# An expert network moved from three reduced-precision products to one fp32 product, with its first bias as a product with ones

## What was changed

The weights stay float32 and are loaded straight into their place after the attention of layer 0; the splitting is gone. Each product of `up` and `down` is one fp32 product. Ahead of each product of `up`, a product of a one-partition row of the bias with a row of ones writes the bias into the same accumulation. Two chunks share a bank of 512 columns, and one Gelu without a bias takes both. The subtractions for low parts are gone, and the running value is kept in two buffers in turn.

```diff
 EXTRA = [(0.16, ("rows", 0)), (0.20, ("rows", 1)), (0.24, ("spread",)), (0.25, ("final", 0))]
-def with_weights(plan):
-
-    out = []
-    for x in plan:
-        out.append(x)
-        if x[0] == "nm":
-            out.append(("conv", x[1]))
-            if x[1] == E1 - 1:
-                out.append(("reload",))
-    return out
-
-
 def build(nc, io, out):
...
         over = ExitStack()
-        HMH, HML = (over.enter_context(nc.sbuf_tensor(n, [P, 2 * FC, OWN], F32R)) for n in ("HMH", "HML"))
-        HMF = over.enter_context(nc.sbuf_tensor("HMF", [P, FC, OWN], F32))
-        CTH, CTL = (over.enter_context(nc.sbuf_tensor(n, [P, OWN], F32R)) for n in ("CTH", "CTL"))
+        W1 = over.enter_context(nc.sbuf_tensor("W1", [P, E1, F1], F32))
+        W2 = over.enter_context(nc.sbuf_tensor("W2", [P, E1, FC, D], F32))
+        HID = over.enter_context(nc.sbuf_tensor("HID", [P, 2 * FC, OWN], F32))
         CWB = over.enter_context(nc.sbuf_tensor("CWB", [P, E1, OWN], F32))
...
         sb("FIRST_PLACE", [P, 4 * 2048])
-        over = ExitStack()
-        PROD = over.enter_context(nc.sbuf_tensor("PROD", [P, 4, 2048], F32))
-        over.close()
-        over = ExitStack()
-        W1H, W1L = (over.enter_context(nc.sbuf_tensor(n, [P, E1, F1], F32R)) for n in ("W1H", "W1L"))
-        W2H, W2L = (over.enter_context(nc.sbuf_tensor(n, [P, E1, FC, D], F32R)) for n in ("W2H", "W2L"))
-        over.close()
-        sb("SECOND_PLACE", [P, 4 * 2048])
+        PROD = sb("PROD", [P, 4, 2048])
+        B1R = PROD[0:1, 0, :].rearrange("p (e f) -> p e f", e=E1)
         over = ExitStack()
...
             return ring[0:H if x == "s" else P, i % 4, 0:w]
-        def weight_parts(n):
-
-            e = n % E1
-            hi, lo = (W1H[:, e, :], W1L[:, e, :]) if n < E1 else (W2H[:, e, :, :], W2L[:, e, :, :])
-            if n >= E1:
-                hi, lo = hi.rearrange("p c d -> p (c d)"), lo.rearrange("p c d -> p (c d)")
-            return WRAW[:, F1 * e:F1 * e + F1], hi, lo
+        def cur(x):
+            return CURS[:, x % 2, :]
         block = ctx.enter_context(nc.Block())
...
                 for x in plans[l]:
-                    if x[0] == "reload":
-
-                        sp.wait_ge(s["w_split"], E1)
-                        load(WRAW[:, :], io["w2"], "raw_loaded")
                     if l == 0 and x == ("nm", 1):
...
             attention(0)
+            sp.wait_ge(s["st_full0"], len(granule_at[0]))
+            load(W1[:, :, :].rearrange("p e f -> p (e f)"), io["w1"], "hidden_loaded")
+            load(W2[:, :, :, :].rearrange("p e c d -> p (e c d)"), io["w2"], "hidden_loaded")
+
             def keys_out(h):
...
                 sp.wait_ge(*done("sum_values", p))
+            load(PROD[0:1, 0, :], io["b1"], "bias_row_loaded")
             fill_rows(1, KT1, QT1)
...
             rows_in(1, 1, "q", 0, PAIRS, "ops_in_11")
-
-            load(WRAW[:, :], io["w1"], "raw_loaded")
             attention(1)
...
             last.then_inc(s["g_turn"], 1)
-            def product(o, wh, wl, xh, xl, start, stop, low_ready=None):
-                mm(o, wh, xh, start=start, stop=False)
-                mm(o, wl, xh, start=False, stop=False)
-                if low_ready:
-                    pe.wait_ge(*low_ready)
-                return mm(o, wh, xl, start=False, stop=stop)
-
             def up(x, e):
-                for f in range(FC):
-                    k = FC * (E1 * x + e) + f
+                for f2 in range(FC // 2):
+                    k = FC // 2 * (E1 * x + e) + f2
                     if k >= FC:
                         pe.wait_ge(s["g_gelu"], k - FC + 1)
-                    product(PS[:, 2 + f, 0:OWN], W1H[:, e, P * f:P * f + P], W1L[:, e, P * f:P * f + P], CTH[:, :], CTL[:, :],
-                            True, True, (s["g_ctl"], x + 1) if e == 0 and f == 0 else None).then_inc(s["g_up"], 1)
+                    for f in (2 * f2, 2 * f2 + 1):
+                        o = PS[:, 2 + k % FC, OWN * (f % 2):OWN * (f % 2) + OWN]
+                        mm(o, B1R[:, e, P * f:P * f + P], ONES[0:1, :].unsqueeze(1).broadcast_to([1, 2, P]), start=True, stop=False)
+                        last = mm(o, W1[:, e, P * f:P * f + P], cur(x), start=False, stop=True)
+                    last.then_inc(s["g_up"], 1)
             def down(x, e):
...
                     k = FC * n + f
-                    pe.wait_ge(s["g_low"], k + 1)
-                    last = product(PS[:, 6 + e % 2, 0:OWN], W2H[:, e, f, :], W2L[:, e, f, :], HMH[:, k % (2 * FC), :], HML[:, k % (2 * FC), :],
-                                   f == 0, f == FC - 1)
+                    pe.wait_ge(s["g_gelu"], k // 2 + 1)
+                    last = mm(PS[:, 6 + e % 2, 0:OWN], W2[:, e, f, :], HID[:, k % (2 * FC), :], start=f == 0, stop=f == FC - 1)
                 last.then_inc(s["g_y"], 1)
             def logits(x):
-                pe.wait_ge(s["g_cur"], x + 1)
                 if x:
...
                 for t in range(2):
-                    last = mm(PS[:, 0, E1 * t:E1 * t + E1], CUR[:, P * t:P * t + P], WG1[:, x, :], start=True, stop=True)
+                    last = mm(PS[:, 0, E1 * t:E1 * t + E1], CURS[:, x % 2, P * t:P * t + P], WG1[:, x, :], start=True, stop=True)
                 last.then_inc(s["g_lg"], 1)
...
                         last.then_inc(s["g_cwb"], 1)
-            pe.wait_ge(s["w_split"], 2 * E1)
+            pe.wait_ge(s["hidden_loaded"], 32)
+            pe.wait_ge(s["bias_row_loaded"], 16)
             for x in range(R1):
-                pe.wait_ge(s["g_cth"], x + 1)
+                pe.wait_ge(s["g_cur"], x + 1)
                 up(x, 0)
...
                     A(OT[:, v % 2, 0:w], PS[:, 6, 0:w], ACT.Copy).then_inc(s[f"o_copied{l}"], 1)
-                def first_parts(x):
-                    raw, hi, _ = weight_parts(x[1])
-                    act.wait_ge(s["raw_loaded"], 16 * (x[1] // E1 + 1))
-                    A(hi, raw, ACT.Copy).then_inc(s["w_high"], 1)
-
-                steps = {"s": exponentials, "nm": side, "rows": side, "spread": side, "out": result, "conv": first_parts}
+                steps = {"s": exponentials, "nm": side, "rows": side, "spread": side, "out": result}
                 for x in plans[l]:
...
                 n = E1 * x + e
-                for f in range(FC):
-                    k = FC * n + f
+                for f2 in range(FC // 2):
+                    k = FC // 2 * n + f2
                     act.wait_ge(s["g_up"], k + 1)
-                    if k >= FC:
-                        act.wait_ge(s["g_low"], k - FC + 1)
-                    A(HMF[:, f, :], PS[:, 2 + f, 0:OWN], ACT.Gelu_apprx_tanh, bias=B1[:, e, f:f + 1])
-                    if f == 0 and n >= 2:
+                    if f2 == 0 and n >= 2:
                         act.wait_ge(s["g_y"], n - 1)
-                    A(HMH[:, k % (2 * FC), :], PS[:, 2 + f, 0:OWN], ACT.Gelu_apprx_tanh, bias=B1[:, e, f:f + 1]).then_inc(s["g_gelu"], 1)
+                    at = 2 * k % (2 * FC)
+                    A(HID[:, at:at + 2, :].rearrange("p f n -> p (f n)"), PS[:, 2 + k % FC, :], ACT.Gelu_apprx_tanh).then_inc(s["g_gelu"], 1)
             def tanh(x):
...
             dve.wait_ge(s["g_turn"], 1)
-            V.tensor_scalar(CUR[:, :], PS[:, 7, 0:OWN], MODC[:, 1, 3:4], MODC[:, 1, 2:3], ALU.mult, ALU.add).then_inc(s["g_cur"], 1)
-            dve.wait_ge(s["g_cur"], 1)
-            V.tensor_copy(CTH[:, :], CUR[:, :]).then_inc(s["g_cth"], 1)
-            dve.wait_ge(s["g_cth"], 1)
-            V.tensor_tensor(CTL[:, :], CUR[:, :], CTH[:, :].bitcast(F32), ALU.subtract).then_inc(s["g_ctl"], 1)
+            V.tensor_scalar(cur(0), PS[:, 7, 0:OWN], MODC[:, 1, 3:4], MODC[:, 1, 2:3], ALU.mult, ALU.add).then_inc(s["g_cur"], 1)
             TIE = PK2[:, K_TIE:K_TIE + 16].rearrange("p (e f) -> p e f", e=E1).unsqueeze(1).broadcast_to([P, 2, E1, E1])
...
                 V.tensor_tensor(CW[:, :, :], TH[:, :, :], SELE[:, :, :], ALU.mult).then_inc(s["g_cw"], 1)
-            def low(x, e):
-                for f in range(FC):
-                    k = FC * (E1 * x + e) + f
-                    at = k % (2 * FC)
-                    dve.wait_ge(s["g_gelu"], k + 1)
-                    V.tensor_tensor(HML[:, at, :], HMF[:, f, :], HMH[:, at, :].bitcast(F32), ALU.subtract).then_inc(s["g_low"], 1)
-
             def weigh(x, e):
...
                 dve.wait_ge(s["g_y_read"], n + 1)
+                before_it, after_it = cur(x) if e == 0 else cur(x + 1), cur(x + 1)
                 if e < E1 - 1:
-                    link(V.tensor_tensor(CUR[:, :], CUR[:, :], ys, ALU.add))
-                    return
-                if x + 1 < R1:
-                    V.tensor_tensor(CTH[:, :], CUR[:, :], ys, ALU.add).then_inc(s["g_cth"], 1)
-                V.tensor_tensor(CUR[:, :], CUR[:, :], ys, ALU.add).then_inc(s["g_cur"], 1)
-                if x + 1 < R1:
-                    dve.wait_ge(s["g_cth"], x + 2)
-                    dve.wait_ge(s["g_cur"], x + 2)
```

(37 more changed lines are left out.)

## What the kernel has to compute

```python
def _more_forward(x, Wg, bg, W1, b1, W2, b2):      # R = 4 rounds, E = 4 experts, h = 128, f = 512
    cur = x
    for r in range(R):
        flat = cur.reshape(-1, h)
        logits = flat @ Wg[r] + bg[r]
        vals, idx = jax.lax.top_k(logits, TOPK)      # TOPK = 2
        w = jax.nn.softmax(vals, axis=-1)
        cw = jnp.sum(jax.nn.one_hot(idx, E, dtype=flat.dtype) * w[..., None], axis=1)
        hmid = jax.nn.gelu(jnp.einsum('nh,ehf->enf', flat, W1) + b1[:, None, :])   # tanh form
        y = jnp.einsum('enf,efh->enh', hmid, W2) + b2[:, None, :]
        out = jnp.einsum('ne,enh->nh', cw, y)
        cur = cur + out.reshape(b, s, h)
    return cur
```

## The kernel as it stood

| | value |
|---|---|
| time, median of 3 | 581.18 us (580.34 to 587.87) |
| profiled execution: span of the slowest core | 584.4 us (cores 567.3 to 584.4) |
| mean granted TensorE clock of that core | 0.780 |
| TensorE products busy | 415.3 us (71%) |
| VectorE busy | 339.7 us (58%) |
| ScalarE busy | 212.2 us (36%) |
| GpSimd busy | 71.8 us (12%) |
| chain that ended last | PE 43%, DVE 26%, DMA 11%, ACT 7%, issue 6%, SPq 5% |

### Profiler output for the unedited kernel

One profiled execution on the slowest core, in us unless ns is written; L12 is line 12 of the kernel. 1 busy time (PEld: TensorE's weight loads), 2 busy tenths in 40 slices (PEclk: granted clock), 3 DMA queues, 4 the chain that ended last, 5 costly groups with the idle time before them and its releaser, 6 DMA issues.

```text
span 584.4 us, 7897 instructions; the slowest of 8 cores (567.3 to 584.4 us)
## 1 busy us (share of the span) xinstructions
PE 415.3 (71%) x2806; PEld 230.7 (39%) x2806; DVE 339.7 (58%) x956; ACT 212.2 (36%) x408; POOL 71.8 (12%) x161
## 2 busy tenths in 40 slices
PE   2706979978679876698957658746078677398886
PEld 2401233313123334463214248613025444298785
DVE  6807535787645776623366396392086660477766
ACT  1300434515234321226511400103025666087765
POOL 3240043000000020007000100102023321000000
PEclk9955567958755778789886788887557997588999
DMA  7944300000000000000000100222600200000000
GB/s 221 188 131 165 97 17 6 12 1 6 1 1 5 1 1 2 6 1 2 5 6 1 57 0 1 38 64 55 161 28 4 76 5 4 3 1 1 2 2 9
DMA packets 14930, 20.25 MB, mean 35 GB/s; under 512 B 4511, under 2 KB 12831, under 8 KB 13984
## 3 DMA queue, kind: packets, MB, share of 16 engines
q1 hardware_dynamic: 14892, 19.76, 13.0%
HBM read 11.82 MB, written 5.34 MB: 29 GB/s over the span
## 4 chain that ended last, share of the span: by engine, by line
PE 43%; DVE 26%; DMA 11%; ACT 7%; issue 6%; SPq 5%; POOL 1%; ACTq 0%; DVEq 0%; POOLq 0%
PE PS L791 7%; PE PS L852 6%; PE PS L715 5%; DMA QT<-NMT 4%; DVE NMA L1299 3%; PE PS L758 3%; DMA KT<-key_parts 2%; DVE PROD L1387 2%; PE PS L875 2%; PE PS L845 2%; DMA KT<-scalar_parts 2%; DVE X L1436 2%; SPq L574 2%; PE PS L763 2%; DVE SCR L1368 2%
## 5 line engine op out<-in xcount | busy, mean ns | idle before, releaser
L1027 ACT ACTIVATE PB<-PS 128x1024 f32<-128x1024 f32 (+3 forms) x128 | 107.5, 861 | 146.2 <-PE PS L791 103.3
L715 PE MATMUL PS<-KT,QT 64*128 64x512 bf16 (+3 forms) x256 | 83.5, 435 | 68.8 <-DMA KT<-key_parts 21.2
L1296 DVE CUSTOM_DVE_ANT_0 CSV<-PS,CAUSAL 128x128 f32<-128x128 f32 (+3 forms) x128 | 57.0, 488 | 52.8 <-PE PS L715 51.8
L1299 DVE TENSOR_REDUCE NMA<-PS 128x1 f32<-128x512 f32 x96 | 61.9, 685 | 42.3 <-PE PS L715 42.0
L715 PEld LDWEIGHTS PS<-KT,QT 64*128 64x128 bf16 x256 | 19.9, 98 | 138.5 <-issue 54.6
L791 PE MATMUL PS<-PB,VA 128*32 128x128 f32 (+3 forms) x896 | 72.9, 433 | 0.8 <-ACT OT L1055 0.5
L758 PE MATMUL PS<-QT,KT 64*128 64x512 bf16 (+3 forms) x192 | 47.4, 392 | 8.3 <-DMA QT<-NMT 4.5
L1158 ACT ACTIVATE HMF<-PS,COLS 128x256 f32<-128x256 f32 x64 | 32.0, 501 | 28.7 <-PE PS L918 28.6
L852 PE MATMUL PS<-PROD,PK 128*128 128x128 f32 x256 | 35.0, 307 | 4.0 <-DVE PROD L1387 4.0
L852 PEld LDWEIGHTS PS<-PROD,PK 128*128 128x128 f32 x256 | 34.3, 221 | 5.4 <-issue 4.6
L1521 DVE TENSOR_TENSOR HML<-HMF,HMH 128x256 fp32r<-128x256 f32 x64 | 26.1, 424 | 17.0 <-ACT HMH L1161 16.6
(11 more groups left out here) (252 smaller groups left out, 704.6 us busy)
## 6 DMA issues: line engine op xcount, KB each, us to landing
KT<-key_parts SPq DMA_DIRECT2D x6, 384.0 KB
CSV<-w SPq DMA_DIRECT2D x2, 1024.0 KB, 8.6
key_parts<-KP SPq DMA_DIRECT2D x4, 384.0 KB, 3.5
PK<-small SPq DMA_DIRECT2D x1, 1125.5 KB, 16.3
CSV<-rope SPq DMA_DIRECT2D x1, 1024.0 KB, 12.0
key_parts<-KP SPq DMA_DIRECT2D x4, 256.0 KB, 3.6
query_parts<-QP SPq DMA_DIRECT2D x2, 384.0 KB, 7.0
QT<-query_parts SPq DMA_DIRECT2D x2, 384.0 KB
```

Of the source, the lines that this page charges most:

```text
L715: mm(PS[:, bank_of(x), 0:wide], QT[r:r + 64, h, 2 * q + r2, P * i:P * i + P], KT[r:r + 64, c, 2 * q + r2, 0:wide], start=True, stop=True). ...
L1027: A(PB[:, n % 6, :, q0:512], PS[:, at:at + 2, q0:512], ACT.Exp, scale=scale).then_inc(s[f"exp_done{l}"], 1)
L1296: V.tensor_tensor_reduce(spill, PS[:, b, 0:wide], CAUSAL[:, 512 - wide:512], 1.0, LOWEST, ALU.add, ALU.max, dst)\
L1299: V.tensor_reduce(dst, PS[:, b, 0:wide], AX.X, ALU.max).then_inc(s[f"vector_read{l}"], 1)
```

## A guess before measuring

The prediction took TensorE to pace the expert network in place of ScalarE: 581 + 32 (longer rounds) + 2.5 (slow first stretch) - 3.5 (splitting work removed), about 612 us, 8 times in 10 between 603 and 620.

## On the chip

New time over old: 1.165, so slower.

The changed kernel took 678.29 us (median of 4, 674.06 to 680.13) against 580.76 us (median of 4) for the kernel before. The ratio is 1.165, with a 95% interval from 1.159 to 1.170: slower by 97.5 us, where 31 us had been forecast. A median is of all executions of a kernel; ratios, and the kernel before where it is named beside a run, leave out those in which the cores of one die ran longer at a lower clock.

The account below looks back on a forecast made before the run.

Parts of the forecast that it names:

- Their columns: Expert network: one-partition bias products still stream 256 columns, so TensorE needs 25 to 26.6 us a round instead of 17.8.
- 32 plus 2.5 in the sum: Expert network: about 32 us added over four rounds, plus 2.5 us for the first 5.4 us at a 0.50 clock.
- ScalarE set the pace of a round before: Expert network before the change: ScalarE's doubled Gelus, 64.4 us in sum, paced four rounds of about 17.8 us each.
- the first step that failed: Expert network: every fp32 record of 256 columns priced at 0.236 us at full clock, about 0.45 us a product, bias included.
- the second step that failed: Expert network: only the first 5.4 us run at a clock of 0.50, costing TensorE about 2.5 us; the rest at full clock.
- its way to the other side: Bias products cost almost nothing, a round needs 18.5 us, attention gains 8 us: about 576 us; no chance of its own given.
- The gain in the attention: Attention of layer 1 loses eight ScalarE copies, GpSimd subtractions and a 1 MB reload: 3 us together with the first split.
- 3.5 us in its sum: Amount subtracted for layer 1 attention work and the first split of the running value, though the text takes 3 us.

## Afterwards

### Why the prediction was wrong

The kernel went from 580.76 to 678.29 us, a ratio of 1.165 (1.159 to 1.170), where 612 us had been forecast, in a range of 603 to 620. The side was right and the size was a third of the true one. The main cause of the measured outcome is the bias products of one partition, put between products of 128 partitions. With the bias given back to the Gelu and all else kept, the kernel took 582.69 us, as before the change. The bias products cost in three ways, and only the first was in the forecast. "The stage" is the expert network, from the first write of the running value to its last sum; its times are medians of the eight cores.

**Their columns: right.** The forecast said that a product of one partition streams its 256 columns like any other, that TensorE would pace a round in place of ScalarE, and that a round would need 25 to 26.6 us. With the bias products widened to 128 partitions the kernel took 615.46 us and its later rounds 24.3 us. The stage went from 71.7 to 100.0 us: 28 us, against 32 plus 2.5 in the sum. The first round, part of it at a clock of 0.50, took 2.7 us more than a later one, against 2.5 in the forecast. A product, put at about 0.45 us although the rows that it was worked out from give 2 x 0.236 = 0.47, measured 0.43 us. The forecast's reading that ScalarE set the pace of a round before was too simple: in the chain of work that ended last, from 545 to 564 us, its two Gelus have 27%, beside shares of VectorE and TensorE. The result doesn't hang on it.

**No term for the changes of shape: the first step that failed.** The forecast took 0.22 to 0.24 us for every fp32 record from products that all had 128 partitions. In the kernel after, bias and weights alternate, and at full clock a product of two records takes 0.63 us instead of 0.43 us, and the weight load after a change starts only with its own product, where with 128 partitions it starts 0.21 us ahead, behind the product before. The time is shown by the runs; that TensorE is emptied at a change is the reading that fits it. The kernel with bias products of 64 partitions shows the price apart from the clock: 30.3 us a round at a clock of 1.00, against 24.3 us with 128. For 32 changes that is 6.0 us a round, 24 us in all.

**No term for a falling clock: the second step that failed, and the larger.** The forecast let the first 5.4 us run at one half and took full clock for the rest, without a reason. TensorE was busy almost without a pause (165.3 of 169.9 us on the slowest core), and still the granted clock of the stage was 0.70 (median of the cores), against 0.94 before. The rounds of the slowest core ran at 0.65 to 0.74, switching between 0.50 (1.2 GHz) and 1.00 (2.4 GHz). Each row has a stretch and its length, the busy time of TensorE's products, its weight loads, VectorE, ScalarE and GpSimd, then the clock and two figures of DMA:

```profile
592.00:596.00 4.00, 4.00 (x9) 1.78 (x8) 0.00 (x0) 0.60 (x1) 0.00 (x0) 0.55 0.00 0
596.00:600.00 4.00, 4.00 (x11) 2.60 (x10) 1.56 (x10) 0.60 (x1) 0.00 (x0) 0.50 0.01 2
...
612.00:616.00 4.00, 4.00 (x20) 2.62 (x20) 0.00 (x0) 1.20 (x2) 0.00 (x0) 1.00 0.00 0
```

In these stretches of 4 us the products are busy for all 4.00 us at either level; a full busy share didn't keep the clock up. The stage is 43 us longer than the columns and the changes account for (167.3 - 100.0 - 24). This part is a remainder, and the clock gives about the same: a mean of 0.70 between 0.50 and 1.00 puts some 100 of the 167 us at one half, where a product took 1.15 us instead of 0.63, an estimated 45 us lost, against 3 us by the same working for 128 partitions (clock 0.97), so 42 us more.

Both the number of partitions and the number of changes matter for it. With 64 partitions instead of 1 the part falls to 15 us, with one partition but a quarter of the changes also to 15 us, with both to 5 us, and with 128 or 96 partitions to nothing beyond the first round that these kernels have too. What the clock answers to is not shown: no run changed the gaps alone with 128 partitions in every product. The Trainium skill, "TensorE: Matmul & The Clock Gate", section "Part 1: The HAM clock gate", has it that activity is what releases the throttle. The busy time of these traces doesn't tell that activity: it was 4.00 us of 4.00 at 0.50 as well as at 1.00.

**Giving the bias to TensorE against leaving it with ScalarE.** With the bias back in the Gelu and every fp32 product kept, the kernel took 582.69 us beside 583.94 us for the kernel before, and a round 17.4 us at a clock of 1.00. So replacing three fp32r products by one fp32 product was about free. The forecast of 18.5 us for a round whose bias products cost almost nothing was within 1.1 us, but that was its way to the other side, 576 us, and they cost 95 us of the stage. That the single fp32 products are too dear in themselves is ruled out.

**The gain in the attention: too large.** The forecast gave 3 us back for the splitting of the weights that leaves the attention of layer 1 and the first split of the running value together, and took off 3.5 us in its sum. From the first exponential there to the start of the expert stage the cores took 72.0 us before and 71.8 us after (medians). The eight copies of ScalarE, 4.9 us of work, set no end there. The stage did start 2.3 us earlier after (496.3 against 498.6 us), but the cores of one run lie 17 us apart there, so this can't be put down to the change.

Together: 28 us for columns, 24 us for changes of shape and 43 us for the clock are the 95.6 us by which the stage grew.

### What to carry to other kernels

A product of few partitions isn't a cheap product: here it took as long for its columns as a full one, made a weight load visible, and the clock fell for its neighbours as well. Where a bias must be added on TensorE, try operands of 96 or 128 partitions (608.20 and 615.46 us, both free of gaps); letting the products of one partition stand together gave back only a part (636.43 us). Here the bias belonged in the Gelu (582.69 us), which had room for it. When a forecast prices a product from rows, the rows should have the same neighbours as well as the same shape.

### What was not expected of the hardware

- A change between products of 128 partitions and of 1 or 64 costs 0.19 us at full clock; between 128 and 96 it costs nothing. This fits the row tilings (32, 64 or all 128 rows) that the page "TensorEngine Tiling (Array Packing)" of the Trainium skill lists under "Available Configurations".
- The clock fell from 1.00 to 0.50 with the products busy 4.00 us of every 4.00, within 3 us of the start of a round in which products of one partition alternated with full ones. With 128 partitions in every product it stayed at 1.00 after the first round.
- An fp32 product of 256 columns is two records of 0.217 us at full clock (0.433 us together), about 3.6 times the 0.12 us of an fp32r product.
